# Cross-attention and a routed feed-forward on eight cores: heads paired by their place in the row group, value products moved forward, transposed copies dealt out anew

### What does this kernel compute?

```python
scores = einsum('bhqd,bhkd->bhqk', Q, K) / sqrt(8)        # 16 heads, 256 queries, 256 keys
scores = where(mask == 0, -1e9, scores)
attn = softmax(scores, axis=-1)
out = einsum('bhqk,bhkd->bhqd', attn, V)                  # then out @ w_o.T + b_o, and the residual
```

### Which lines change?

Early pairs are now two row groups at the same place s, where they were two places of one row group. The first three transposes get a wait for the fifth, sixth and seventh maximum. The early value products come in two halves, after pairs 0 and 1 and after pairs 2 and 3; the first half takes the place of a matmul that kept TensorE awake. The seventh pair's copy goes from ScalarE to VectorE, ahead of the reciprocal; the first half of the last pair's copy goes from VectorE to ScalarE. The transpose of the widened reciprocals goes from in front of the late value products to between their halves. Bank numbers change to fit.

```diff
--- before.py
+++ after.py
@@ -52,8 +52,8 @@
 WO0, GW0, OPACK = 0, P, P + E
 
 SCORE_BANK = {(r, s): r + RG * (s // 2) for r in range(RG) for s in range(SL)}
-X_BANK, Z_BANK, O_BANK, L_BANK = 0, 1, 3, 6
-UP_BANK = (4, 5, 7, 2)
+O_BANK, Z_BANK, X_BANK, L_BANK = 0, 1, 2, 6
+UP_BANK = (4, 5, 7, 3)
 GATE_BANK = (Z_BANK, X_BANK, Z_BANK, X_BANK)
 
 
@@ -61,15 +61,15 @@
 K_BANK = (4, 3)
 
 
-PAIR_HEADS = [[(r, 0), (r, 1)] for r in range(RG)] + [[(r, s), (r + 1, s)] for r in (0, 2) for s in (2, 3)]
-
-
-TURN_BANK = (0, 1, 2, 3, 0, 1, 2)
+PAIR_HEADS = [[(r, s), (r + 1, s)] for s in (0, 1) for r in (0, 2)] + [[(r, s), (r + 1, s)] for r in (0, 2) for s in (2, 3)]
+
+
+TURN_BANK = (0, 1, 2, 3, 1, 2, 3)
 LAST = PAIRS - 1
 LAST_TURN_BANK = (4, 5)
 
 
-ACT_COPIES = (3, 6)
+ACT_COPIES = (3,)
 
 
 def build(nc, x, kpack, qpack, wvT, opack, rows, mask, wgT, wuT, wdT, out):
@@ -274,7 +274,7 @@
             def early_values(s):
                 for c in range(KC):
                     for r in range(RG):
-                        head_values(r, s, c)
+                        head_values(2 * s + r // 2, r % 2, c)
 
             def keep_awake(count, bank):
 
@@ -314,25 +314,27 @@
             for s in (2, 3):
                 for r in range(RG):
                     head_scores(r, s, start=(s == 2))
+            pe.wait_ge(top_ready, 5)
             turn(0)
             pe.wait_ge(bias_ready, 1)
             for b in (4, 5):
                 last = mask_bank(b)
             last.then_inc(late_ready, 1)
+            pe.wait_ge(top_ready, 6)
             turn(1)
             for b in (6, 7):
                 last = mask_bank(b)
             last.then_inc(late_ready, 1)
+            pe.wait_ge(top_ready, 7)
             turn(2)
             pe.wait_ge(top_ready, 8)
             keep_awake(1, 3)
             turn(3)
-            pe.wait_ge(*copied(0))
-            keep_awake(1, 0)
+            pe.wait_ge(*copied(1))
+            early_values(0)
             turn(4)
             pe.wait_ge(*copied(2))
             pe.wait_ge(*copied(3))
-            early_values(0)
             early_values(1)
             turn(5)
             turn(6)
@@ -341,14 +343,14 @@
             nc.tensor.matmul(x1cT_sum, xb_centred[:, :], ident[:, :], start=False, stop=False, skip_group_check=True)
             pe.wait_ge(*copied(4))
             pe.wait_ge(*copied(5))
-            pe.wait_ge(zinv_ready, 1)
-            nc.tensor.transpose(ps[:, Z_BANK, 0:P], zwide[:, :, :].rearrange("q h d -> q (h d)"), ident[:, :]).then_inc(zT_ps, 1)
             pe.wait_ge(*copied(6))
             for c in range(KC):
                 for r in range(RG):
                     head_values(4 + r // 2 * 2, r % 2, c)
-            pe.wait_ge(pT_dve, PAIRS - len(ACT_COPIES))
-            pe.wait_ge(pT_act, len(ACT_COPIES) + 1)
+            pe.wait_ge(zinv_ready, 1)
+            nc.tensor.transpose(ps[:, Z_BANK, 0:P], zwide[:, :, :].rearrange("q h d -> q (h d)"), ident[:, :]).then_inc(zT_ps, 1)
+            pe.wait_ge(*copied(5))
+            pe.wait_ge(pT_act, len(ACT_COPIES) + 2)
             for c in range(KC):
                 for r in range(RG):
                     last = head_values(5 + r // 2 * 2, r % 2, c)
@@ -458,9 +460,9 @@
             exponentials(5)
             exponentials(6)
             exponentials(7)
-            turned_copy(6)
-            act.wait_ge(turned, LAST + 2)
-            nc.scalar.activation(probT[:, LAST, :, 1, :], t_place(LAST, 1), ACT.Copy).then_inc(pT_act, 1)
+            for i in range(2):
+                act.wait_ge(turned, LAST + 1 + i)
+                nc.scalar.activation(probT[:, LAST, :, i, :], t_place(LAST, i), ACT.Copy).then_inc(pT_act, 1)
             act.wait_ge(zT_ps, 1)
             nc.scalar.activation(zT[:, :], ps[:, Z_BANK, 0:P], ACT.Copy).then_inc(zT_ready, 1)
 
@@ -511,7 +513,7 @@
             def masked_max(*heads):
                 for n in heads:
                     j, i = divmod(n, 2)
-                    dve.wait_ge(s_ready, j + 1)
+                    dve.wait_ge(s_ready, PAIR_HEADS[j][i][0] + 1)
                     nc.vector.tensor_tensor_reduce(
                         out=minus_masked[:, j, i, :], in0=s_place(*PAIR_HEADS[j][i]), in1=bias[:, :], scale=-1.0,
                         scalar=TAKEN, op0=ALU.add, op1=ALU.min,
@@ -542,12 +544,10 @@
             late_max(1)
             turned_copy(4)
             turned_copy(5)
+            turned_copy(6)
             dve.wait_ge(p_ready, H)
             link(nc.vector.reciprocal(zinv[:, :], z[:, :]))
             nc.vector.tensor_copy(zwide[:, :, :], zinv[:, :].unsqueeze(2).broadcast_to([P, H, DK])).then_inc(zinv_ready, 1)
-            dve.wait_ge(turned, LAST + 1)
-            nc.vector.tensor_copy(probT[:, LAST, :, 0, :], t_place(LAST, 0)).then_inc(pT_dve, 1)
-
             dve.wait_ge(pv_done, 1)
             dve.wait_ge(zT_ready, 1)
             nc.vector.tensor_tensor(oT[:, :], o_ps, zT[:, :], ALU.mult).then_inc(oT_ready, 1)
```

### What does the profiler show before the change?

How to read it: one execution, slowest core, us unless ns; L and a number is a source line. 1 busy time by engine, 2 the same in 40 slices (tenths; PEclk the granted TensorE clock), 3 DMA queues, 4 the chain that set the end, 5 groups by cost and what they waited for, 6 DMA issues and landing times.

```text
span 35.1 us, 760 instructions; the slowest of 8 cores (34.2 to 35.1 us)
## 1 busy us (share of the span) xinstructions
PE 30.7 (87%) x269; PEld 23.3 (66%) x269; DVE 21.9 (62%) x73; ACT 16.4 (47%) x50; POOL 7.8 (22%) x29
## 2 busy tenths in 40 slices
PE   0999969989599999899999989999999999999300
PEld 0333067874566544676677769999999999999100
DVE  0000626593999999994770371588898988983300
ACT  0096003140999999999983003880167426000000
POOL 3894060000797687000000006200000000000000
DMA  0039976789999999897200000000000000000020
GB/s 0 0 76 353 138 102 90 207 256 339 307 347 347 347 337 337 268 357 286 119 0 0 0 0 0 0 0 0 9 0 0 0 19 0 0 0 0 0 64 11
DMA packets 1587, 4.14 MB, mean 118 GB/s; under 512 B 176, under 2 KB 1200, under 8 KB 1200
## 3 DMA queue, kind: packets, MB, share of 16 engines
q1 hardware_dynamic: 1296, 3.84, 37.9%
q10 hardware_dynamic: 288, 0.26, 2.1%
HBM read 4.03 MB, written 0.07 MB: 117 GB/s over the span
## 4 chain that ended last, share of the span: by engine, by line
PE 54%; DVE 19%; ACT 10%; DMA 8%; issue 2%; DVEq 0%
PE ps L367 10%; PE ps L413 10%; PE ps L377 10%; DMA x_sb<-in_x 8%; ACT prob L443 8%; DVE minus_masked L515 8%; PE ps L264 4%; PE ps L244 4%; DVE minus_top L523 3%; PE ps L270 3%; DVE q_placed L508 2%; DVE probT L529 2%; PE ps L297 2%; PE ps L360 1%; ACT probT L449 1%
## 5 line engine op out<-in xcount | busy, mean ns | idle before, releaser
L264 PE MATMUL ps<-ident,prob 128*128 128x128 f32 x32 | 5.2, 286 | 0.2
L282 PE MATMUL ps<-const-bfloat16-1.0 128*32 128x512 bf16 x10 | 4.3, 578 | 0.8 <-PEq L659 0.8
L264 PEld LDWEIGHTS ps<-ident,prob 128*128 128x128 f32 x32 | 3.3, 140 | 2.6 <-ACT prob L439 1.3
L367 PE MATMUL ps<-x1cT,wu_sb 128*128 128x128 f32 x32 | 4.1, 278 | 0.0
L377 PE MATMUL ps<-x2T,wg_sb 128*128 128x128 f32 x32 | 4.1, 275 | 0.0
L475 ACT ACTIVATE gate<-ps 128x512 f32<-128x512 f32 x4 | 2.4, 597 | 3.5 <-PE ps L377 3.5
L439 ACT ACTIVATE prob<-minus_masked,minus_top 128x256 f32<-128x256 f32 x8 | 3.9, 495 | 0.0
L367 PEld LDWEIGHTS ps<-x1cT,wu_sb 128*128 128x128 f32 x32 | 3.8, 192 | 0.0
L377 PEld LDWEIGHTS ps<-x2T,wg_sb 128*128 128x128 f32 x32 | 3.8, 192 | 0.0
L443 ACT ACTIVATE prob<-ps,minus_top 128x256 f32<-128x256 f32 x8 | 3.7, 477 | 0.1
L413 PE MATMUL ps<-wd_sb,hid 128*128 128x128 f32 x32 | 3.8, 276 | 0.0
(11 more groups left out here) (107 smaller groups left out, 45.3 us busy)
## 6 DMA issues: line engine op xcount, KB each, us to landing
wu_sb<-in_wuT SPq DMA_DIRECT2D x1, 1088.0 KB, 8.3
wg_sb<-in_wgT SPq DMA_DIRECT2D x1, 1088.0 KB, 11.3
wd_sb<-in_wdT SPq DMA_DIRECT2D x1, 1088.0 KB, 14.0
k_in<-in_kpack ACTq DMA_DIRECT2D x1, 192.0 KB, 3.2
mask_sb<-in_mask SPq DMA_DIRECT2D x1, 128.0 KB, 4.0
o_in<-in_opack SPq DMA_DIRECT2D x1, 80.0 KB, 5.0
row_sb<-in_rows SPq DMA_DIRECT2D x1, 80.0 KB, 6.1
q_in<-in_qpack SPq DMA_DIRECT2D x1, 66.0 KB, 3.0
```

Of the source, the lines that this page charges most:

```text
L264: last = nc.tensor.transpose(t_place(j, i)[:, c, :], prob[:, j, i, c * P:(c + 1) * P], ident[:, :])
L282: nc.tensor.matmul(ps[0:ROWS, bank, :], ones[:, 0:ROWS], ones, start=True, stop=True, skip_group_check=True)
L367: last = nc.tensor.matmul(ps[:, UP_BANK[k], i * P:(i + 1) * P], wu_sb[:, n * P:(n + 1) * P], x1cT[:, :], start=True, stop=True)
```

### How fast was the old version?

| what | value |
|---|---|
| time, median of 3 runs | 36.78 us (36.7 to 38.18) |
| the profiled execution | 36.83 us, its span 35.1 us |
| spans of the eight cores | 34.2 to 35.1 us |
| granted TensorE clock, mean | 1.0 of full speed on all cores |
| busy: TensorE matmul, VectorE, ScalarE, GpSimd | 30.7 (87%), 21.9 (62%), 16.4 (47%), 7.8 us (22%) |
| chain that ended last | TensorE 54%, VectorE 19%, ScalarE 10%, DMA 8% |

### What happened to the run time?

The edit cost 0.86% of the run time.

The changed kernel took 36.98 us (median of ten runs, 36.88 to 38.38) against 36.74 us for the kernel before, measured beside it. The ratio is 1.0086, with a 95% interval of 1.0053 to 1.0119: slower, by about 0.2 to 0.4 us. The profiled execution of the changed kernel was a disturbed one (38.15 us; core 0 began its maxima at 9.56 us, the other cores between 7.59 and 8.28), so its rows are read on core 3, and the cores are compared by stretches that begin at the first maximum.

A forecast was written before the change was run, and what follows sets the result against it. The prediction took one chain to bound the kernel: maxima, exponentials, last transposes, late value products. It summed 0.2 us less at the products' end, less up to 0.1 at the front, to 36.6 us, range 36.3 to 36.9.

The forecast's parts named there:

- what happens here reaches the end almost whole: Chain of maxima, exponentials, last transposes and late value products: a gain there should reach the kernel's end almost whole.
- The gain at the end: Late value products: first 16 run from about 17.9 us, the others end near 19.2 in place of 19.40; 0.2 us less.
- The front: First transposes wait for the fifth maximum (10.31 us), their copy could start near 10.95; costs the chain 0 to 0.1 us.
- The way to the other side: Front wait delays VectorE and all exponentials by 0.2 us, reciprocals behind the copy cost the rest; nothing won, 36.95 us.

### Why was the prediction wrong?

The forecast was a small gain, 36.6 us; measured were 36.98 us against 36.74. The main cause of the loss is two pieces of order that the change brings, each shown by itself. The first is the transposes' wait for later maxima: put alone into the kernel before, it made the front (first maximum to the fifth pair's exponentials) 4.76 us in place of 4.64. The second is the break in the late value products, with the transpose of the reciprocals between their halves: alone in the kernel before, it made the back (from there to the output product) 6.45 us in place of 6.33, ratio 1.0059. With the maxima reordered and the back, copies included, put back in the changed kernel, it took 36.6 us beside 36.6. That what happens here reaches the end almost whole was right: behind the output product it is 15.65 us before and 15.64 after.

- **The gain at the end, forecast at 0.2 us: the step that failed.** The forecast said that before the change the late value products began late because the widened reciprocals had to be transposed first, and that the first half could start near 17.9 us, once VectorE had copied the seventh pair, in place of 18.39. The first part was right: TensorE's weight loader, which loads the weights ahead of each matmul, stood still for 0.14 us ahead of that transpose, and its load began 0.12 us after the reciprocals had been widened. But the start moved by 0.25 us and not by 0.49: from 5.18 to 4.93 us after the fifth pair's exponentials, where 17.9 would be 4.77. The forecast looked at when the operands were ready and not at what TensorE still had in front of them; at 17.9 us, where it put the first products, the centred input's product had just begun and ran to 18.11. And what the start gained was given back behind it: the transpose of the reciprocals takes 0.26 us of the chain between the halves, after 0.28 ahead of them, and the products themselves take 1.17 us in place of 1.01.
- **The new deal of the copies brought nothing either.** The forecast put the end of the seventh pair's copy on VectorE near 17.9 us, and that is what ScalarE had reached before (17.88). Measured, it ended 4.78 us after the fifth pair's exponentials began, before the change 4.75. It even holds the products as tightly as TensorE does: with the centred input's product taken out from between, on the cores where that move met no late operand, they started at the same 4.93 us, released by this copy.
- **The price of the break was left out.** The forecast took each half of the products at 0.5 us, half of 1.01. They took 0.60 and 0.57. At each change between the two kinds of work TensorE's weight loader stands still, in the timeline of core 3 of the changed kernel (the last bracket is the idle time ahead of a row, where the view gives it):

```profile
...
17.02 0.30 PEld L343 LDWEIGHTS ps<-ident,xb_centred 128*128 128x128 f32 x2
17.44 0.40 PEld L270 LDWEIGHTS ps<-probT,v_wide 128*32 128x32 f32 x16
18.04 0.14 PEld L351 LDWEIGHTS ps<-ident,zwide 128*128 128x128 f32 x1 [0.20 <-issue]
18.30 0.38 PEld L270 LDWEIGHTS ps<-probT,v_wide 128*32 128x32 f32 x16
18.87 0.30 PEld L360 LDWEIGHTS ps<-xb,ident 128*128 128x128 f32 x2 [0.20 <-issue]
...
```

  The products use 32 columns of the array each, four groups of columns side by side; the transpose uses all 128. Where the full-width work follows these products, the loader waits 0.20 us for nothing that the profile shows; where the products follow the full-width work, its rows leave 0.12 us (17.32 to 17.44, 18.18 to 18.30). One 128-wide transpose among the products adds one pause of each kind, 0.32 us; the wait for the reciprocals that it saves was 0.14. The difference, 0.18 us, less some 0.03 of the loads themselves (0.78 us for the two halves, 0.81 in one go), is the 0.15 us of the back's loss, an estimate from these rows. The early products, halved too, show the break off the critical path: two records of 0.64 us where one of 1.08 had been. The Trainium skill, "TensorEngine Tiling (Array Packing)", section "Key Properties", says that a change of the tiling mode, unlike a change of tile, drains TensorE. The trace agrees with that in the 0.20 us ahead of each change to the full width in these rows; that a drain is what these pauses consist of is argued from the rows and not isolated by a run.
- **The front, forecast at 0 to 0.1 us: right mechanism, too small.** The forecast let the transposes end and the copy start at 10.95 us, just before VectorE was free at 11.01. It left 0.05 us for handing over and took four transposes at 0.59. On core 3 of the changed kernel the fifth maximum was complete at 9.58 us, the transposes started at 9.64, took 0.67, and the copy started at 10.34: 0.76 us, not 0.64. Nor was there time until 11.01: by the timeline the copy's record began at 10.93 before, overlapping the maximum ahead of it. The copy started 2.56 us after the first maximum in place of 2.42 to 2.46, and that is the measured 0.12 us. The way to the other side that the forecast named, a front wait of 0.2 us together with the reciprocals behind the copy, gave 36.95 us, close to the 36.98 in part by luck: it had the wait right, at almost twice its size, but the reciprocals weren't late (widened by 17.74 us, their transpose at 18.04); the break was what cost the rest.

### What carries over to other kernels?

Before you count a gain from an operand that is ready sooner, look at what the consuming engine still has in front of that instruction, and at what the new order puts behind it. A chain of waits whose pieces join end to end can hide a short wait: here 0.14 us for the reciprocals, seen only in the rows of the weight loader. Whether reciprocals that are ready sooner, with the products left in one go, would gain it was not tried. Count the breaks that a new order makes: 16 products of 32 columns each on either side of one full-width transpose took 1.17 us, 32 in one go 1.01. And where a new wait asks for the fifth of several results, the order of those results is the cheap thing to change: the needed maximum third in place of fifth took the front back from 4.76 to 4.65 us.

### What did the runs show of the hardware that was not expected?

- A VectorE copy of 128x512 from PSUM took 0.61 us of the chain directly behind another VectorE instruction and 0.69 us after an idle gap; the two records overlap in the first case. ScalarE copied the same shape in 0.59 to 0.61 us. So handing this copy from ScalarE to an idle VectorE costs 0.08 us before it gains anything.
- A weight load that waited for a VectorE copy began 0.12 us after that copy's end, on all cores of the kernel before (0.115 to 0.117 us after the reciprocals were widened). Between a full-width load and the 32-column loads of the products the loader stood still for 0.12 us, the other way round for 0.20.
- On core 3 of the changed kernel four full-width transposes released by VectorE cost 0.76 us from the end of the maximum that frees the bank to the start of the copy that reads them: 0.06 of handing over, 0.67 of work, 0.03 of handing over.
- The start of GpSimd's chain, set by a transfer, lay at 8.82 us on one core and 10.42 on another in one execution of the kernel with the centred input's product moved forward. In the two kernels compared here it had time in hand; the product, moved forward by some 2 us, met it on four of eight cores, at up to 0.6 us.
